# Other steps for the last cross-attention beside the feed-forward, for the copies of turned rows, and for the down sums

### Which function is being tuned?

```
x = layernorm(x + latent_attention(x))                  # 32 causal heads
x = layernorm(x + cross_attention(x, ctx, ctx, mask))   # 32 heads, 8 key groups, 64 context rows
x = layernorm(x + feed_forward(x))

def feed_forward(x):                       # x in bfloat16
    qg, sg = dynamic_quant(x, inv_gate)    # round(x * inv / scale), scale = max|row| / 127
    qu, su = dynamic_quant(x, inv_up)
    gate, up = quant_gemm(qg, sg, w_gate), quant_gemm(qu, su, w_up)       # 1024 -> 512
    inter = clip(silu(gate) * up, -10, 10)
    qi, si = dynamic_quant(inter, inv_inter)
    return quant_gemm(qi, si, w_down)      # 512 -> 1024
```

### What does the change do?

The units of the last batch start every second step (3, 5, ... 17) instead of three in two; the other batches keep theirs. Their stored blocks get a semaphore each, so that a tile's load waits for its own block. The second half of the cross keys is split one step before unit 4 starts, in every batch (step 8 instead of 9; step 10 for the last). On ScalarE the copies of turned rows move from the feed-forward part of a step to the front of it. Sum, centring and store of a tile each come one step earlier. The last pieces of the down weights are scaled and split one step later in part.

```diff
-KEY_STEP = (2, UNIT_STEP[SB])
+LAST_STEP = [3 + 2 * u for u in range(UNITS)]
+KEY_STEP = [(2, steps[SB] - 1) for steps in [UNIT_STEP] * (BATCHES - 1) + [LAST_STEP]]
...
-TURN_G, TURN_U, GATE, UP, SCALE_I, TURN_I, OUTER, SUM, CENTRE, STORE = -1, 0, 0, 1, 2, 3, 4, 6, 7, 8
+TURN_G, TURN_U, GATE, UP, SCALE_I, TURN_I, OUTER, SUM, CENTRE, STORE = -1, 0, 0, 1, 2, 3, 4, 5, 6, 7
...
-SCALE_STEP = [N - 11 + i for i in range(8)] + [N - 1] * 4 + [N] * 4 + [N + 1] * 4 + [N + 2] * 4
-SPLIT_STEP = SCALE_STEP[:16] + [N + 2] * 8
+SCALE_STEP = [N - 11 + i for i in range(8)] + [N - 1] * 4 + [N] * 4 + [N + 1] * 3 + [N + 2] * 3 + [N + 3] * 2
+SPLIT_STEP = SCALE_STEP[:16] + [N + 2] * 4 + [N + 3] * 4
...
-def unit_at(l, after):
+def unit_at(c, l, after):
     back = X_STAGES.index(after) if after in X_STAGES else after
-    return next((u for u in range(UNITS) if UNIT_STEP[u] + back == l), None)
+    return next((u for u in range(UNITS) if (UNIT_STEP if c < BATCHES - 1 else LAST_STEP)[u] + back == l), None)
...
-                            sp.dma_start(x2_dram[SB * c + i], y[:, c % 2, i, :]).then_inc(x2_st, 16)
+                            sp.dma_start(x2_dram[SB * c + i], y[:, c % 2, i, :]).then_inc(x2_last[i] if c == BATCHES - 1 else x2_st, 16)
...
-                        sp.wait_ge(x2_st, 16 * max(t + 1, SB * (BATCHES - 1)))
+                        if t < NB - SB:
+                            sp.wait_ge(x2_st, 16 * (NB - SB))
+                        else:
+                            sp.wait_ge(x2_last[t - NB + SB], 16)
                         sp.dma_start(x2[:], x2_dram[t]).then_inc(x2_ld, 16)
...
+                def turned_rows(n):
                     t = tile_at(n, TURN_U)
                     if t is not None:
                         for k in range(2):
                             whole(quT[:, 4 * k:4 * k + 4, :], ("tu", t, k))
                     t = tile_at(n, TURN_G)
                     if t is not None:
                         for k in range(2):
                             whole(qgT[:, 4 * k:4 * k + 4, :], ("tg", t, k))
+
+                def feed_forward(n):
...
                         nc.scalar.copy(qlat[0][:, k % 2, :], full(("q", k))).then_inc(q_hi, 1)
+                    turned_rows(n)
                     if b >= 1:
                         cross_early(b - 1, l)
```

More of the change, by code:

```diff
@@ L169, in ring_uses @@
         elif stage in X_STAGES:
-            u = unit_at(l, stage)
+            u = unit_at(b - 1, l, stage)
             if b >= 1 and u is not None:
@@ L369, in decoder_program @@
             "xT_hi", "xp_hi", "xmax", "xsub", "xexp", "xinv", "xres"))
-        x2_st = sem("x2_st")
+        x2_st, x2_last = sem("x2_st"), [sem(f"x2_last{i}") for i in range(SB)]
         w3_ld, w_mul, w_hi, w_lo = [sem(f"w3_ld{g}") for g in range(3)], sem("w_mul"), sem("w_hi"), sem("w_lo")
@@ L513, in step @@
                                              ctx_in[c].rearrange("t (q k d) -> k t q d", k=2, d=XD)[k]).then_inc(vb_ld, 16)
-                        u = unit_at(l, 7)
+                        u = unit_at(c, l, 7)
                         if u is not None and u >= SB:
@@ L557, in _ @@
                     step(n)
-                sp.wait_ge(x2_st, 16 * NB)
+                sp.wait_ge(x2_st, 16 * (NB - SB))
+                for i in range(SB):
+                    sp.wait_ge(x2_last[i], 16)
                 sp.wait_ge(out_st[0], 8 * NB)
@@ L1045, in cross_early @@
                 def cross_early(c, l):
-                    u = unit_at(l, 0)
+                    u = unit_at(c, l, 0)
                     if u is not None and u < SB:
@@ L1051, in cross_early @@
                                              scale=rstd1[:]).then_inc(x1_done, 1)
-                    u = unit_at(l, 6)
+                    u = unit_at(c, l, 6)
                     if u is not None and u >= SB:
@@ L1057, in cross_early @@
                                              scale=rstd2[:]).then_inc(x2_done, 1)
-                    u = unit_at(l, 2)
+                    u = unit_at(c, l, 2)
                     if u is not None:
@@ L1063, in cross_out @@
                 def cross_out(c, l):
-                    u = unit_at(l, "xT")
+                    u = unit_at(c, l, "xT")
                     if u is not None:
                         nc.scalar.copy(x1T[0][:], full(("xT", c, u)).rearrange("p (k s) -> p k s", k=SB)).then_inc(xT_hi, 1)
-                    u = unit_at(l, "xv")
+                    u = unit_at(c, l, "xv")
                     if u is not None:
@@ L1071, in cross_out @@
                             nc.scalar.copy(avT[:, k, :], full(name)[:VCOL, :]).then_inc(drained[bank_of(name)], 1)
-                    u = unit_at(l, "xp")
+                    u = unit_at(c, l, "xp")
                     if u is not None:
@@ L1114, in feed_forward @@
                             whole(qgT[:, 4 * k:4 * k + 4, :], ("tg", t, k))
+                def feed_forward(n):
+                    t = tile_at(n, SCALE_G + 1)
+                    if t is not None:
+                        rounded(qg[:], rg, f_ag, f_qg, t)
+                    t = tile_at(n, SCALE_U + 1)
+                    if t is not None:
+                        rounded(qu[:], ru, f_au, f_qu, t)
                     t = tile_at(n, GATE)
@@ L1168, in step @@
                         c = b - 1
-                        if l in KEY_STEP:
-                            cross_keys_high(c, KEY_STEP.index(l))
+                        if l in KEY_STEP[c]:
+                            cross_keys_high(c, KEY_STEP[c].index(l))
                         if l == 2:
@@ L1328, in cross_sums @@
                 def cross_sums(c, l):
-                    u = unit_at(l, "xo")
+                    u = unit_at(c, l, "xo")
                     if u is not None:
@@ L1361, in cross_logits @@
                 def cross_logits(c, l):
-                    u = unit_at(l, 1)
+                    u = unit_at(c, l, 1)
                     if u is not None:
@@ L1382, in cross_late @@
                 def cross_late(c, l):
-                    if l in KEY_STEP:
-                        hf = KEY_STEP.index(l)
+                    if l in KEY_STEP[c]:
+                        hf = KEY_STEP[c].index(l)
                         dve.wait_ge(kb_hi, 2 * c + hf + 1)
@@ L1390, in cross_late @@
                         last.then_inc(kb_lo, 1)
-                    u = unit_at(l, -1)
+                    u = unit_at(c, l, -1)
                     if u is not None and u < SB:
@@ L1402, in cross_late @@
                         stats(y[:, c % 2, u, :], st1, mv1, nm1, ve1, x1_stat, x1_mean, x1_var, t)
-                    u = unit_at(l, 5)
+                    u = unit_at(c, l, 5)
                     if u is not None and u >= SB:
@@ L1589, in cross @@
                         nc.gpsimd.tensor_tensor(vb[1][:], vb_raw[:], vb[0][:].bitcast(F32), ALU.subtract).then_inc(vb_lo, 1)
-                    u = unit_at(l, 4)
+                    u = unit_at(c, l, 4)
                     if u is not None:
```

### Where does the old version spend its time?

The page is one execution under the profiler, slowest core; times in us unless marked ns, Lnnn a source line. Parts: engine busy times, 40 slices in busy tenths (PEclk is TensorE's granted clock), DMA queues, the critical chain, the costliest instruction groups (busy, mean ns, idle before and its releaser), DMA issues.

```text
span 2550.9 us, 37884 instructions
## 1 busy us (share of the span) xinstructions
PE 2472.0 (97%) x13656; PEld 2123.4 (83%) x13656; DVE 1713.0 (67%) x3539; ACT 1532.6 (60%) x3277; POOL 572.4 (22%) x480
## 2 busy tenths in 40 slices
PE   8999999999999999999999999999999999978897
PEld 6888888888888888888888888888888888866786
DVE  4566666666777765556877766566777777776665
ACT  5655555655666665555666665556665656556563
POOL 3201110221112131211111231311212111363452
PEclk9999999999999999999999999999999999989899
DMA  8344444452422345334323345235232343511143
GB/s 314 103 163 159 142 144 159 140 177 100 134 98 81 104 139 185 110 117 133 96 84 104 122 133 190 100 105 175 96 103 81 120 129 126 173 54 58 59 149 99
DMA packets 168984, 322.42 MB, mean 126 GB/s; under 512 B 20320, under 2 KB 78432, under 8 KB 166240
## 3 DMA queue, kind: packets, MB, share of 16 engines
q1 hardware_dynamic: 168800, 320.00, 38.0%
HBM read 250.74 MB, written 69.21 MB: 125 GB/s over the span
## 4 chain that ended last, share of the span: by engine, by line
PE 83%; ACT 7%; DVE 6%; POOL 2%; issue 1%; DMA 0%; SPq 0%; DVEq 0%; POOLq 0%
PE ps L723 23%; PE ps L596 10%; PE ps L737 9%; PE ps L810 6%; PE ps L580 5%; PE ps L613 5%; PE ps L697 3%; PE ps L667 3%; PE ps L665 3%; PE ps L668 3%; PE ps L666 3%; PE ps L664 3%; PE ps L687 2%; PE ps L757 2%; ACT prob L934 1%; ACT r_turn L913 1%
## 5 line engine op out<-in xcount | busy, mean ns | idle before, releaser
L723 PE MATMUL ps<-wvo,outT 128*128 128x512 f32 x3072 | 744.9, 396 | 7.3 <-DVE cq L1295 3.3
L723 PEld LDWEIGHTS ps<-wvo,outT 128*128 128x128 f32 x3072 | 566.0, 188 | 136.2 <-issue 13.7
L934 ACT ACTIVATE prob<-ps,nmax 128x512 f32<-128x512 f32 (+3 forms) x512 | 268.0, 526 | 337.6 <-DVE nmax L1240 331.7
L1315 DVE TENSOR_TENSOR y<-ps,y 128x512 f32<-128x512 f32 x512 | 329.9, 680 | 65.2 <-PE ps L723 61.9
L1615 POOL TENSOR_TENSOR r_turn<-r_turn,sin 128x512 f32<-128x512 f32 x64 | 82.8, 1293 | 991.9 <-ACT r_turn L913 991.9
L596 PE MATMUL ps<-cq,wabs 128*128 128x512 f32 x1152 | 298.6, 403 | 0.3 <-DVE cq L1295 0.3
L941 ACT ACTIVATE prob<-prob,rinv 128x512 f32<-128x512 f32 (+3 forms) x512 | 246.2, 552 | 59.7 <-DVE rinv L1492 59.7
L737 PEld LDWEIGHTS ps<-pT,kv 128*128 128x128 f32 x1536 | 245.4, 188 | 35.5 <-DVE y L1315 4.8
L737 PE MATMUL ps<-pT,kv 128*128 128x512 f32 (+3 forms) x1536 | 262.2, 320 | 7.5 <-DVE y L1315 4.1
L1240 DVE TENSOR_REDUCE nmax<-ps 128x1 f32<-128x512 f32 (+3 forms) x512 | 251.6, 491 | 17.5
L596 PEld LDWEIGHTS ps<-cq,wabs 128*128 128x128 f32 x1152 | 208.1, 189 | 39.9 <-issue 0.6
(11 more groups left out here) (172 smaller groups left out, 4539.2 us busy)
## 6 DMA issues: line engine op xcount, KB each, us to landing
wvo<-keep_o SPq DMA_DIRECT2D x192, 512.0 KB, 5.3
wabs<-keep_q SPq DMA_DIRECT2D x288, 192.0 KB, 2.5
keep_o<-wvo SPq DMA_DIRECT2D x64, 512.0 KB, 5.3
wv_raw<-wvp SPq DMA_DIRECT2D x16, 1152.0 KB, 6.9
keep_q<-wabs SPq DMA_DIRECT2D x96, 192.0 KB, 2.8
pw_raw<-wdm SPq DMA_DIRECT2D x30, 512.0 KB, 3.8
wq_raw<-wqp SPq DMA_DIRECT2D x32, 256.0 KB, 2.6
y<-x SPq DMA_DIRECT2D x4, 2048.0 KB, 10.5
```

Of the source, the lines that this page charges most:

```text
L723: last = nc.tensor.matmul(dst, outT[oi][:, p % 2, hh, P * i:P * i + P], wvo[wi][:, hh, SEQ * g:SEQ * g + SEQ], start=(hh == 0 and c == 0), ...
L934: nc.scalar.activation(prob[:, PCOL[i]:PCOL[i] + P * (i + 1)], ps[:, bk, c0:c0 + P * (i + 1)], ACT.Exp, bias=nmax[:, i:i + 1], accum_out=r ...
L1315: nc.vector.tensor_tensor(dst, full(name), dst, ALU.add).then_inc(drained[bank_of(name)], 1)
```

### How long did it take before?

| what | value |
| --- | --- |
| time, median of 3 runs | 2549.3 us (2548.05 to 2551.91) |
| the profiled execution's own time | 2552.69 us |
| its span | 2550.9 us, mean granted TensorE clock 0.989 |
| TensorE products (PE) busy | 2472.0 us, 97% |
| TensorE weight loads (PEld) busy | 2123.4 us, 83% |
| VectorE (DVE) busy | 1713.0 us, 67% |
| ScalarE (ACT) busy | 1532.6 us, 60% |
| GpSimd (POOL) busy | 572.4 us, 22% |
| chain that ended last | PE 83%, ACT 7%, DVE 6%, POOL 2% |

### What was expected?

The prediction took TensorE, 97% busy, to bound the kernel. Its terms, 14 us of idle time, 3 us of clock and 5 us at the end, made 22 us off 2549.3: 2527 us, range 2511 to 2542.

### Did it help?

New time over old: 0.9871, so faster.

The changed kernel takes 2516.9 us (median of 4 runs, 2515.05 to 2518.2) beside 2549.78 us for the kernel before in the same comparison: ratio 0.9871, 95% interval 0.9856 to 0.9886, 32.9 us less.

A forecast was written before the change was run, and what follows sets the result against it.

The forecast's parts named there:

- TensorE idle in the last 300 us is what there is to win: Last batch's cross-attention between feed-forward tiles: TensorE, 97% busy overall, idles most there, 32.0 us in four 50 us stretches from 2250 us.
- 17 us in the middle: Four 50 us stretches from 2250 us: 14 us of TensorE idle time and 3 us of clock would be gained.
- The idle term: Four stretches from 2250 us: somewhat under half of TensorE's 32.0 us idle time would go, 14 us.
- two reasons given for it with a wait beside them: Last batch: copies ahead of exponentials end a 6.5 us bank wait; down sums leaving the next product's half step, 5.8 us.
- The clock term: Same four stretches: the lower granted clock is worth at most 20 us, of which 3 us would be gained.
- Each link of a unit's chain has a longer half step: Last batch's units: one per tile instead of four in three gives each link more time; no separate size.
- Copies ahead of the exponentials free the banks that TensorE waited 6.5 us for: ScalarE, last batch: the rows' copies placed before the exponentials free PSUM banks that TensorE waited 6.5 us for.
- The down sums held up the next down product by 5.8 us: Last batch: down sums no longer run in the half step of the next down product, which waited 5.8 us for them.
- VectorE, close to TensorE's load, keeps the rest of the waits: Last batch: with a unit in every tile VectorE's work per tile nears TensorE's, so the remaining idle time stays; no size.
- 5 us at the end: Kernel's end: the last sum, 3.71 us late for a store, would follow the last product instead, gaining about 5 us.
- The way to the slower side: VectorE's fuller half step falls behind TensorE, and last four tiles' loads each wait some 5 us: about 2560 us; slower 0.05.

### Why the prediction came out right

The main cause: units of the last cross-attention one per tile, always starting on the same half step, together with the down sums in the half step beside their product. These two parts alone take the kernel before to 2513.9 us (ratio 0.9857, interval 0.9842 to 0.9871), the whole gain of the change. With the spacing come the earlier split of the cross keys and the semaphores of the stored blocks, which were not tried by themselves; without the spacing the kernel that has them and all the rest gains only 3.8 us. The spacing alone gives 14.9 us (2534.8 us). The sums with the old spacing give 3.8 us (2546.0 us, with the moved copies and pieces in). So some 14 of the 32.9 us (32.9 - 14.9 - 3.8) come only from both together. The reason lies in the middle: the spacing takes away TensorE's waits for the cross sums (7.0 us before, none after), and the earlier sums clear VectorE's queue ahead of the next unit's logits, on which the exponentials wait (7.4 us of TensorE's waits with the spacing alone).

Point by point:

- **TensorE idle in the last 300 us is what there is to win: right.** Nothing changed ahead of 2250 us. From there to the last up product TensorE's idle time fell from 32.0 to 13.9 us.

- **17 us in the middle (14 of idle time, 3 of clock): the mis-sized term. It was 30.0 us, 18.1 of idle time and 11.9 of clock.** The idle term was near, in part by luck: it was not added up from waits, and of the two reasons given for it with a wait beside them the copies brought nothing, and the sums acted another way. The clock term was four times too small. The prediction had the bound in hand: mean granted clocks of 0.83, 0.90, 0.97 and 0.90 in four stretches of 50 us are worth up to 20 us. It took 3 us of them, without a reason; the share that it took of the idle time, 14 of 32, would have given 9. The clock falls behind TensorE's long waits: after the 6.47 us that TensorE stood in the kernel before, the granted clock is 0.50, and a 512-column product takes 0.63 us at first and 0.40 us a microsecond later, at 1.00. With the waits gone from 2300 us on, the three stretches up to 2450 us run at 1.00. A us of idle time taken away brought 0.66 us of clock with it (11.9 by 18.1). That is an average and no fixed price: with the sums at their old steps TensorE idled 8.8 us more than in the changed kernel, mostly in waits of 1.5 to 2.2 us, and its products took only 1.0 us more.

```profile
2413.91 1.94 PE L766 MATMUL ps<-ident,lg 128*128 128x128 f32 x8 [6.47 <-ACT qgT L1091]
...
2418.66 0.63 PE L810 MATMUL ps<-w_lo,qgT 128*128 128x512 f32 x1
2419.09 0.63 PE L810 MATMUL ps<-w_hi,qgT 128*128 128x512 f32 x1
...
2419.83 0.40 PE L810 MATMUL ps<-w_hi,qgT 128*128 128x512 f32 x1
2420.07 0.39 PE L810 MATMUL ps<-w_lo,qgT 128*128 128x512 f32 x1
```

```profile
2413.91:2419.52 5.61, 5.61 (x28) 5.32 (x29) 3.25 (x6) 3.88 (x7) 0.00 (x0) 0.50 0.00 0
2419.83:2430.00 10.17, 10.17 (x55) 8.07 (x54) 8.99 (x28) 8.28 (x11) 5.52 (x6) 1.00 0.42 157
```

  These are rows of TensorE in the kernel before (start us, us, instruction, idle before), and two stretches with their granted clock (0.50 and 1.00, behind the busy times). The lower level is 1.2 GHz, the upper 2.4 GHz: starts 0.43 us apart become 0.24 us once it is back.

- **Each link of a unit's chain has a longer half step, with one unit per tile instead of four in three: right in its direction, but it is the lesser part.** With the old spacing in the changed kernel it took 2546.0 us, 29.1 us more. With as many units in two tiles as in the change but in neighbouring pairs, so that half of them start on the other half step, it took 2537.5 us: 20.6 of these 29.1 us. More room per unit does little as long as a unit's turn back falls into the step of another's scores (TensorE waits 2.3 us there for a bank in the run with pairs, 7.0 us with the old spacing), and as long as a normalisation stands ahead of an exponential before its statistics are there. Whether the meeting of stages or the less even work of pairs costs more was not separated.

- **Copies ahead of the exponentials free the banks that TensorE waited 6.5 us for: wrong.** With the copies put back the changed kernel took 2513.4 us (ratio 0.9862, interval 0.9847 to 0.9877), and TensorE waited 1.8 us for such banks in all. The copy named in the 6.5 us was only the last of a queue. Ahead of it ScalarE had stood:

```profile
2408.54 1.24 ACT L1056 ACTIVATE y<-y,shift,rstd 128x1024 f32<-128x1024 f32 x1 [5.86 <-POOL shift L1532]
2409.80 1.28 ACT L1061 ACT_TABLE_LOAD   x1
2411.09 1.06 ACT L1061 ACTIVATE lg<-lg 128x1024 f32<-128x1024 f32 x1
...
2413.19 1.06 ACT L1091 ACTIVATE qgT<-ps 128x512 fp32r<-128x512 f32 x2
```

  This is ScalarE in the kernel before. For 5.86 us it waits for the shift of a normalisation whose statistics VectorE started only at 2405.50 us; the exponential, the rounding and the copy are held up behind it. From 2250 to 2450 us ScalarE's waits for such shifts were, in the kernel before and then in the changed one:

```profile
ACT y L1050 <- POOL shift L1532: 21.3, 4, 7.2
...
ACT y L1056 <- POOL shift L1532: 16.1, 4, 5.9
```

```profile
ACT y L1057 <- POOL shift L1542: 7.7, 2, 4.2
```

  37.4 us fell to 7.7. The 1.28 us of the table load are on this chain for each unit, since SiLU and the exponential take turns. The Trainium skill, in "ScalarE: Activation LUTs", section "What ACT_TABLE_LOAD costs", gives about 1283 ns for the load, which these rows show, and about 1380 ns more for a drain: they do not show that, since the exponential starts 0.01 us behind the load and the load 0.02 us behind the normalisation's end.

- **The down sums held up the next down product by 5.8 us: true, but the waits named were 4.9 us behind the last up product (2.28 and 2.58) and 1.0 us ahead of it.** In the middle the sums hurt by their place in VectorE's queue. With sums, centring and stores at their old steps the changed kernel took 2532.7 us, 15.8 us more, and 9.8 of the 14.1 us between the profiled executions lie in the middle: the sum and its statistics stand ahead of the next unit's logits, which start 8.8 us behind the gating and not 5.0, and TensorE waits 9.1 us for exponentials and not 1.7. The prediction had no term for this.

- **VectorE, close to TensorE's load, keeps the rest of the waits: wrong where units follow each other.** In 200 us from 2250 us on VectorE is busy for 172.2 us in the changed kernel, TensorE for 186.1, so the load was read rightly. But from 2300 us on, with VectorE busy for 127.9 us in 150, TensorE loses 2 us. Of the 13.9 us that are left 11.8 lie in the first 50 us; there TensorE waits 7.2 us for the first unit's rows, whose statistics VectorE starts at 2258.96 us behind 3.52 us of key splits.

- **5 us at the end, since the last sum no longer waits for a store: right.** It was 4.5 us; the last sum starts behind the last product and not 3.71 us late behind a store.

- **The way to the slower side (VectorE's fuller half step, and loads of the last four tiles just behind their stores) did not come about.** The sum fits in while TensorE runs the up product: in the tile whose gating starts at 2378.68 us VectorE is done with sum and statistics 0.25 us before the up product ends. No wait of TensorE in the changed kernel leads to a load of a tile.

Left open: why the first unit's rows come later in the changed kernel than with the copies at their old place (TensorE waits 7.2 us and 4.3 us). The two kernels' ratios do not tell them apart.

### What carries over to other kernels?

Two chains that share in-order engines are laid out by which stages meet in a step, not only by load: give them a common period, so that each stage of one always meets the same stage of the other, and put what TensorE asks for next ahead of what can wait. A wait that names an engine's last copy is followed back along that engine's queue to the first idle time in it before anything is moved. Where the granted clock falls behind waits, the waits' price is their length and the slow products after them: here two thirds as much again for the waits that the change took away (up to 6.5 us long), and about a tenth for waits of 1.5 to 2.2 us. It is read from the rows behind the waits.

### What did the runs show of the hardware that was not expected?

A VectorE operation from SBUF to SBUF stretched beside GpSimd. The scaling of the inner rows takes 0.49 us by itself and 1.25 us in the tiles that have a unit's logits: GpSimd's subtraction on the logits runs then, and the scaling ends 0.28 us after it. In four later tiles it takes 1.91 to 1.92 us beside a product of GpSimd of 2.17 us, and ends just as far behind that. Rows of the changed kernel, first GpSimd's, then VectorE's in such a tile and near the end:

```profile
2386.34 1.91 POOL L1612 TENSOR_TENSOR lg<-lg,mx 128x1024 f32<-128x1024 f32 x1 [2.30 <-DVE mx L1390]
```

```profile
2387.28 1.25 DVE L1464 TENSOR_SCALAR qi<-qi,ri 128x512 f32<-128x512 f32 x1
...
2500.85 0.49 DVE L1464 TENSOR_SCALAR qi<-qi,ri 128x512 f32<-128x512 f32 x1
```

GpSimd ends at 2388.25 us, VectorE at 2388.53 us. The Trainium skill has a reason in "SBUF — State Buffer", section "Who interferes with whom": a VectorE operation in a two-port mode, which `tensor_scalar` can enter, shares a pair of ports with GpSimd, and whichever comes first holds the pair for its whole instruction while the other is blocked. The trace agrees in this pair of rows, where VectorE comes second; it does not show the mode. What it cost was not measured: no wait of TensorE from 2250 us on names the scaled rows, but VectorE's work behind them starts 0.76 us later (1.25 less 0.49).
